# An adapter, LayerNorm and quantised feed-forward kernel: the input is loaded a second time with features on partitions, the projections get two PSUM sets each, and ScalarE normalises every block

### What does this kernel compute?

```python
Wd, bd, Wu, bu, g, b = (w[profile_ids] for w in (down_w, down_b, up_w, up_b, ln_g, ln_b))
z = relu(einsum('bsh,bhk->bsk', x, Wd) + bd)          # 256 -> 128
y = x + einsum('bsk,bkh->bsh', z, Wu) + bu            # 128 -> 256
c = (y - mean(y)) * rsqrt(var(y) + 1e-5) * g + b
c = act_qdq(c)                                        # int16, scale from max|c| of all tiles
up, gate = act_qdq(c @ qdq(w_up).T), act_qdq(c @ qdq(w_gate).T)      # 256 -> 768
o = act_qdq(act_qdq(gate * qdq16(sigmoid(gate))) * up)
out = x + o @ qdq(w_down).T                           # 768 -> 256
```

### Which lines change?

x comes in a second time, already with features on partitions, from the input `x_turned` (which the kernel read before only for the residual at the end) into `ubuf`, in the place that c of the same tile takes later. The transposes of x and the copies of their results go. The down projection alternates between banks 0 and 1, the up projection between banks 2-3 and 4-5, c is turned through banks 6 and 7. TensorE projects tile t+1 down ahead of projecting tile t up. ScalarE normalises all four blocks of every tile but the last, VectorE none of them. The steps of the gate weights on VectorE come one tile later, and the load of w_gate as well; down weights, up weights and bias have semaphores of their own.

```diff
--- before.py
+++ after.py
@@ -46,7 +46,6 @@
     HABS_AFTER_UMAX = {2: 19}
     ABS_ORDER = [*HABS_AFTER_COPY, *HABS_AFTER_UABS]
     TOP_AT = 3
-    ACT_BLOCKS = 3
 
 
     WARM = (7, 10, 10, 5, 9, 4)
@@ -122,11 +121,13 @@
         wd = [cut(gbuf, HC * K) for _ in range(T)]
         wu = [cut(gbuf, H) for _ in range(T)]
         bu = [cut(gbuf, H) for _ in range(T)]
-        xT = [cut(gbuf, TE) for _ in range(2)]
+        at[0] += 2 * TE
         xb = [cut(gbuf, TE) for _ in range(2)]
         ys = [cut(gbuf, TE) for _ in range(2)]
         yn = [cut(gbuf, TE) for _ in range(2)]
         zT = [cut(gbuf, S) for _ in range(2)]
+        xT = [ubuf[:, TE * t:TE * (t + 1)] for t in range(T)]
+        ZB, YB, CB = 0, 2, 6
         prows = cut(gbuf, K + 2 * H)[0:NPROF, :]
         NB = WN // BLOCK
         wscale = cut(gbuf, 3 * 2 * NB).rearrange("p (m k n) -> p m k n", m=3, k=2)
@@ -188,12 +189,15 @@
 
         ids_in, prow_in = sem("ids_in"), sem("prow_in")
         x_in = [sem(f"x_in{t}") for t in range(T)]
-        w_in = [sem(f"w_in{t}") for t in range(T)]
+        xT_in = [sem(f"xT_in{t}") for t in range(T)]
+        wd_in = [sem(f"wd_in{t}") for t in range(T)]
+        wu_in = [sem(f"wu_in{t}") for t in range(T)]
+        bu_in = [sem(f"bu_in{t}") for t in range(T)]
         wnat_in = [sem(f"wnat_in{m}") for m in range(3)]
         const_ok, hot_ok = sem("const_ok"), sem("hot_ok")
         pcol_ps, pcol_sb = sem("pcol_ps"), sem("pcol_sb")
         pow_ok, yn2_ok = sem("pow_ok"), sem("yn2_ok")
-        xT_ps, xT_sb, z_ps, z_sb, y_ps, y_sb = (sem(n) for n in ("xT_ps", "xT_sb", "z_ps", "z_sb", "y_ps", "y_sb"))
+        z_ps, z_sb, y_ps, y_sb = (sem(n) for n in ("z_ps", "z_sb", "y_ps", "y_sb"))
         xb_ok, stat_ok, mv_ok, var_ok, rstd_ok, yn_ok = (sem(n) for n in ("xb_ok", "stat_ok", "mv_ok", "var_ok", "rstd_ok", "yn_ok"))
         c_ps, c_sb, cmax_ok = sem("c_ps"), sem("c_sb"), sem("cmax_ok")
         wamax_ok, wscale_ok, wwhole_ok, wint_ok, wdeq_ok, wT_ps, wT_sb = (
@@ -243,7 +247,6 @@
         def _(sp):
 
             sp.dma_start(ids[:, :], profile.rearrange("(a t) -> a t", a=1).to_broadcast([NPROF, T])).then_inc(ids_in, 16)
-            sp.dma_start(xs[0], x_t[0]).then_inc(x_in[0], 16)
             sp.dma_start(prows[:, 0:K], down_b).then_inc(prow_in, 16)
             sp.dma_start(prows[:, K:K + H], ln_g).then_inc(prow_in, 16)
             sp.dma_start(prows[:, K + H:K + 2 * H], ln_b).then_inc(prow_in, 16)
@@ -251,12 +254,13 @@
             for t in range(T):
                 r = sp.value_load(ids[0:1, t:t + 1], min_val=0, max_val=NPROF - 1)
                 sp.dma_start(wd[t].rearrange("p (c k) -> p c k", c=HC),
-                             down_w[bass.ds(r, 1), :, :].rearrange("a (c p) k -> p (a c) k", p=P)).then_inc(w_in[t], 16)
-                sp.dma_start(wu[t], up_w[bass.ds(r, 1), :, :].rearrange("a k h -> k (a h)")).then_inc(w_in[t], 16)
-                sp.dma_start(bu[t], up_b[bass.ds(r, 1), :].to_broadcast([P, H])).then_inc(w_in[t], 16)
+                             down_w[bass.ds(r, 1), :, :].rearrange("a (c p) k -> p (a c) k", p=P)).then_inc(wd_in[t], 16)
+                sp.dma_start(wu[t], up_w[bass.ds(r, 1), :, :].rearrange("a k h -> k (a h)")).then_inc(wu_in[t], 16)
+                sp.dma_start(xs[t], x_t[t]).then_inc(x_in[t], 16)
+                sp.dma_start(bu[t], up_b[bass.ds(r, 1), :].to_broadcast([P, H])).then_inc(bu_in[t], 16)
                 if t + 1 < T:
-                    sp.dma_start(xs[t + 1], x_t[t + 1]).then_inc(x_in[t + 1], 16)
-                for m, (after, w) in enumerate(((0, w_gate), (T - 2, w_up), (T - 1, w_down))):
+                    sp.dma_start(xT[t + 1], x_turned[t + 1]).then_inc(xT_in[t + 1], 16)
+                for m, (after, w) in enumerate(((1, w_gate), (T - 2, w_up), (T - 1, w_down))):
                     if t == after:
                         sp.dma_start(wnat[m].rearrange("p (c k) -> p c k", k=w.shape[1]),
                                      w.rearrange("(c p) k -> p c k", p=P)).then_inc(wnat_in[m], 16)
@@ -303,7 +307,7 @@
             def add_bias(t):
 
                 pool.wait_ge(x_in[t], 16)
-                pool.wait_ge(w_in[t], 48)
+                pool.wait_ge(bu_in[t], 16)
                 if t >= 2:
                     pool.wait_ge(y_sb, t - 1)
                 pool.tensor_tensor(xb[t % 2].rearrange("p (q h) -> p q h", q=Q),
@@ -378,31 +382,18 @@
 
         @block.scalar
         def _(act):
-            def copy_xT(t):
-                act.wait_ge(xT_ps, t + 1)
-                if t >= 2:
-                    act.wait_ge(z_ps, t - 1)
-                act.activation(xT[t % 2], ps[:, 0:HC, :], ACT.Copy).then_inc(xT_sb, 1)
-
             def relu_z(t):
                 act.wait_ge(z_ps, t + 1)
                 if t >= 2:
                     act.wait_ge(y_ps, t - 1)
-                act.activation(zT[t % 2], ps[:, 2, :], ACT.Relu, bias=pcols[:, 0, t:t + 1]).then_inc(z_sb, 1)
+                act.activation(zT[t % 2], ps[:, ZB + t % 2, :], ACT.Relu, bias=pcols[:, 0, t:t + 1]).then_inc(z_sb, 1)
 
             def scale_c(t):
 
                 act.wait_ge(c_ps, t + 1)
                 for c in range(HC):
-                    act.activation(ubuf[:, TE * t + S * c:TE * t + S * (c + 1)], ps[:, 5 + c, :], ACT.Identity,
+                    act.activation(ubuf[:, TE * t + S * c:TE * t + S * (c + 1)], ps[:, CB + c, :], ACT.Identity,
                                    scale=pcols[:, 1 + c, t:t + 1], bias=pcols[:, 1 + HC + c, t:t + 1]).then_inc(c_sb, 1)
-
-            act.wait_ge(const_ok, 4)
-            act.activation(topi[:, :], half_neg[:, 0:1], ACT.Sigmoid).then_inc(table_ok, 1)
-            copy_xT(0)
-            act.wait_ge(pcol_ps, 1)
-            act.activation(pcols[:, :, :], ps[:, 7, 0:NPC * T].rearrange("p (n t) -> p n t", t=T), ACT.Copy).then_inc(pcol_sb, 1)
-            act.wait_ge(pcol_sb, 1)
 
             def normalise(t, blocks):
 
@@ -414,14 +405,21 @@
                                          scale=rstd[:, t % 2, q:q + 1], bias=nmr[:, t % 2, q:q + 1])
                 ins.then_inc(yn_ok, 1)
 
+            act.dma_start(xT[0], x_turned[0]).then_inc(xT_in[0], 16)
+            act.wait_ge(const_ok, 4)
+            act.activation(topi[:, :], half_neg[:, 0:1], ACT.Sigmoid).then_inc(table_ok, 1)
+            act.wait_ge(pcol_ps, 1)
+            act.activation(pcols[:, :, :], ps[:, 7, 0:NPC * T].rearrange("p (n t) -> p n t", t=T), ACT.Copy).then_inc(pcol_sb, 1)
+            act.wait_ge(pcol_sb, 1)
+
+            relu_z(0)
             for t in range(T):
-                relu_z(t)
+                if t + 1 < T:
+                    relu_z(t + 1)
                 if t >= 2:
                     scale_c(t - 2)
-                if t + 1 < T:
-                    copy_xT(t + 1)
                 if t >= 1:
-                    normalise(t - 1, range(ACT_BLOCKS))
+                    normalise(t - 1, range(Q))
             scale_c(T - 2)
             normalise(T - 1, range(Q // 2))
             scale_c(T - 1)
@@ -625,15 +623,14 @@
                 dve.wait_ge(xb_ok, t + 1)
                 if t >= 2:
                     dve.wait_ge(yn_ok, t - 1)
-                    dve.wait_ge(yn2_ok, t - 1)
                 if t < T - 1:
-                    dve.tensor_tensor(ys[s], ps[:, 3:5, :].rearrange("p a n -> p (a n)"), xb[s], ALU.add).then_inc(y_sb, 1)
+                    dve.tensor_tensor(ys[s], ps[:, YB + 2 * s:YB + 2 * s + 2, :].rearrange("p a n -> p (a n)"), xb[s], ALU.add).then_inc(y_sb, 1)
                     dve.wait_ge(y_sb, t + 1)
                 for q in range(Q):
                     if t == T - 1 and q % 2 == 0:
 
                         dve.wait_ge(y_ps, T + q // 2)
-                        dve.tensor_tensor(ys[s][:, H * q:H * (q + 2)], ps[:, 3 + q // 2, :], xb[s][:, H * q:H * (q + 2)],
+                        dve.tensor_tensor(ys[s][:, H * q:H * (q + 2)], ps[:, YB + 2 * s + q // 2, :], xb[s][:, H * q:H * (q + 2)],
                                           ALU.add).then_inc(y_sb, 1)
                         dve.wait_ge(y_sb, T + q // 2)
                     dve.bn_stats(stats[:, s, q, :], ys[s][:, H * q:H * (q + 1)]).then_inc(stat_ok, 1)
@@ -644,11 +641,9 @@
                 dve.wait_ge(mv_ok, t + 1)
                 dve.tensor_scalar(nmean[:, s, :], mv[:, s, :, 0], -1.0, None, ALU.mult)
                 dve.tensor_scalar(rstd[:, s, :], mv[:, s, :, 1], LN_EPS, None, ALU.add).then_inc(var_ok, 1)
-                gate_weights(t)
+                gate_weights(t - 1)
                 if t >= 3:
                     take_cmax(t - 3)
-                if t < T - 1:
-                    normalise(t, range(ACT_BLOCKS, Q))
             normalise(T - 1, range(Q // 2, Q))
             for t in range(T - 3, T - 1):
                 take_cmax(t)
@@ -824,46 +819,37 @@
             pe.wait_ge(const_ok, 4)
             keep_clock(WARM[0])
 
-            def transpose_x(t):
-                pe.wait_ge(x_in[t], 16)
-                if t >= 1:
```

(46 more changed lines are left out.)

### What did one profiled run look like?

How to read it: one execution, slowest core, us unless ns; L and a number is a source line. 1 busy time by engine, 2 the same in 40 slices (tenths; PEclk the granted TensorE clock), 3 DMA queues, 4 the chain that set the end, 5 groups by cost and what they waited for, 6 DMA issues and landing times. The chain is left out here.

```text
span 377.9 us, 3146 instructions
## 1 busy us (share of the span) xinstructions
PE 321.7 (85%) x958; PEld 167.3 (44%) x958; DVE 273.2 (72%) x325; ACT 197.3 (52%) x180; POOL 100.5 (27%) x62
## 2 busy tenths in 40 slices
PE   7987686899999999999999999940017999999997
PEld 6655463844444444444444334410016444444445
DVE  0397999999996657569996889988798855555111
ACT  2354765613332433419999987888984433333300
POOL 0456635103940000023000006829991000000000
PEclk9898999999999999999999999995555999999999
DMA  5994000000000000000423300053460033333221
GB/s 158 370 330 174 1 0 1 2 2 0 0 0 0 0 0 0 2 1 42 196 95 167 167 0 0 2 203 131 167 254 24 1 111 111 111 111 107 85 87 56
DMA packets 11581, 30.85 MB, mean 82 GB/s; under 512 B 1048, under 2 KB 6960, under 8 KB 10800
## 3 DMA queue, kind: packets, MB, share of 16 engines
q1 hardware_dynamic: 11568, 30.70, 22.3%
HBM read 20.21 MB, written 10.49 MB: 81 GB/s over the span
## 5 line engine op out<-in xcount | busy, mean ns | idle before, releaser
L921 PE MATMUL ps<-ubuf,wuT 128*128 (+1 forms) x192 | 84.0, 594 | 0.9 <-ACT ubuf L464 0.9
L921 PE MATMUL ps<-ubuf,gbuf 128*128 128x512 f32 (+1 forms) x192 | 83.1, 593 | 0.7 <-DVE ubuf L668 0.7
L966 PE MATMUL ps<-ubuf,wdT 128*128 128x512 f32 x168 | 74.0, 603 | 1.0 <-ACT ubuf L532 1.0
L921 PEld LDWEIGHTS ps<-ubuf,wuT 128*128 128x128 f32 x192 | 35.9, 190 | 47.3 <-issue 44.6
L441 ACT ACTIVATE gbuf<-ps 128x1024 f32 (+1 forms) x24 | 24.6, 1023 | 60.8 <-PE ps L921 60.8
L921 PEld LDWEIGHTS ps<-ubuf,gbuf 128*128 128x128 f32 x192 | 36.1, 190 | 44.9 <-issue 44.4
L966 PEld LDWEIGHTS ps<-ubuf,wdT 128*128 128x128 f32 x168 | 32.5, 194 | 41.9 <-issue 41.4
L554 DVE TENSOR_REDUCE mx<-gbuf (+1 forms) x24 | 28.7, 1214 | 20.4 <-ACT gbuf L441 20.4
L822 PE MATMUL ps<-ident 128*128 128x128 f32 x90 | 15.6, 343 | 29.7 <-DVE mx L769 28.0
L351 POOL TENSOR_SCALAR gbuf<-gbuf,sc 128x3072 int16<-128x3072 f32 x8 | 22.6, 2825 | 58.1 <-DVE sc L574 55.8
L791 DVE SCALAR_TENSOR_TENSOR gbuf<-ps,sc,gbuf 128x1024 f32<-128x1024 f32 x7 | 9.0, 1284 | 38.8 <-PE ps L966 38.8
(11 more groups left out here) (94 smaller groups left out, 428.5 us busy)
## 6 DMA issues: line engine op xcount, KB each, us to landing
up_spill<-ubuf SPq DMA_DIRECT2D x4, 1536.0 KB, 5.0
gbuf<-in_x SPq DMA_DIRECT2D x8, 512.0 KB, 6.1
gbuf<-in_x_turned SPq DMA_DIRECT2D x8, 512.0 KB, 3.7
out<-gbuf SPq DMA_DIRECT2D x7, 512.0 KB, 2.9
ubuf<-up_spill SPq DMA_DIRECT2D x2, 1536.0 KB, 7.9
gbuf<-up_spill SPq DMA_DIRECT2D x4, 768.0 KB, 5.4
gbuf<-in_L_cond_down_w SPq DMA_DIRECT2D x8, 128.0 KB, 4.2
gbuf<-in_L_cond_up_w SPq DMA_DIRECT2D x8, 128.0 KB, 4.3
```

The lines of the kernel that those rows point to most:

```text
L921: ins = pe.matmul(ps[:, j, :], wT[:, I * c + P * j:I * c + P * (j + 1)], ubuf[:, bass.ds(TE * position + S * c, S)], start=c == 0, stop=c ...
L966: ins = pe.matmul(ps[:, 2 * s + c, :], wdT[:, H * j + P * c:H * j + P * (c + 1)], oq32[s][:, S * j:S * (j + 1)], start=j == 0, stop=j == I ...
```

### What were the times without the change?

| | before |
|---|---|
| median of 3 runs | 380.08 us (378.67 to 381.53) |
| profiled execution | 379.64 us, span 377.9 us, mean granted TensorE clock 0.937 |
| busy: PE, DVE, ACT, POOL | 321.7, 273.2, 197.3, 100.5 us |
| DMA moved | 30.85 MB, 22.3% of 16 engines' span on the main queue |
| adds of x and projection on DVE, tiles 0 to 6, and first half of tile 7, start | 15.81, 23.39, 31.79, 40.18, 47.12, 54.07, 61.01, 65.95 us |
| first gate matmul (L921) | 77.78 us |

### Did it help?

Faster: a run takes 2.4% less time than it did.

The kernel after took 371.34 us (median of 4 runs, 368.68 to 373.06) against 380.5 us before: ratio 0.9758, 95% interval 0.9716 to 0.9799, faster by 2.4% or 9.2 us. 368.5 us with a range of 365 to 373 was predicted. A run over 1.5% above the fastest of its kernel counts as slow and stays out of the ratios; the only one is of 373.42 us, in the last experiment.

The account below looks back on a forecast made before the run. VectorE's block beside GpSimd's bias add set 6.95 us a tile; afterwards a two-tile loop, 4.9 a tile. A gain of 7.7 us by the fifth add, 12 with later tiles, less about 0.5, gave 368.5 us, range 365 to 373.

Parts of the forecast that it names:

- terms for VectorE's tile: Late tile on VectorE: add 1.21, statistics 1.41, aggregation and small operations about 0.6, maximum 1.21, wait 0.29, block 2.41 us.
- The new period: Late tiles: a loop over two tiles of about 9.8 us with handovers sets the pace, 4.9 us a tile.
- one gain of 12 us: First stage: 7.7 us won up to the fifth add, 12 with the later tiles.
- Term 1: Front: first add at about 15 us (15.81 before), second at 20 (23.39), waiting for 4.2 MB more of loads.
- Term 2: Middle: weight quantisation stays on VectorE, one tile later; fifth add near 39.5 us (47.12 before).
- Term 3: End of the stage: about 0.5 us goes back, as ScalarE has four blocks of tile 6 ahead of the last tile.
- The way to the other side: Late loads keep TensorE at half clock, its 4.5 us become 9 a tile for six tiles, 392 us; slower given 0.02.

Follow-up runs that it names:

- the last experiment: The kernel after with the load of the gate weights (768 KB) issued behind the loads of tile 2 instead of tile 1; 370.99 us, ratio to before 0.9779.

### Why was the prediction right in the main and wrong in three terms?

**Main cause: VectorE no longer normalises a block beside GpSimd's bias add.** Before, each late tile took 6.95 us, 2.41 of them in one VectorE block that took 0.32 us with GpSimd idle, since it ended only 0.16 us behind a bias add that GpSimd had just begun. In tile 6, where no bias add stands beside it any more, the same block took 0.41 us in the kernel before:

```profile
65.62 0.41 DVE L614 TENSOR_SCALAR gbuf<-gbuf,ubuf 128x256 f32<-128x256 f32 x1 [0.29 <-POOL ubuf L334]
```

The prediction named this block as the limit. Its terms for VectorE's tile add up to 7.1 us, not 6.95, as neighbouring rows overlap a little; nothing hangs on that. Both directions of the test agree: the kernel before with only these blocks moved to ScalarE took 370.8 us (0.9781 of before, 0.9733 to 0.9829), level with the whole change at 371.34; the whole change with only this block put back took 381.94 us (1.0027 of before, 0.9998 to 1.0056), and its tiles were 6.95 us apart again. That the block was long because of the bias add rests on these rows alone; no run kept the block on VectorE and moved the bias add. The Trainium skill, page "SBUF — State Buffer", section "Who interferes with whom", says of the SBUF port pair that VectorE and GpSimd share that, where a VectorE instruction runs in a two-port mode, the one that issues first holds the pair for the whole instruction and the other fully blocks; `tensor_scalar` is among the forms that can. The block of 2.41 us, begun 0.09 us behind a bias add of 2.34 us, agrees with it.

**The new period was right.** With the block gone, a loop over two tiles (up projection, mean and variance, GpSimd's power, four blocks, transposes) was forecast to set the pace, 9.8 us or 4.9 a tile. Measured: adds of tiles 4, 5 and 6 at 43.04, 47.72 and 52.66 us, 4.7 and 4.9 apart. The loop closes in the rows: behind the add of tile 4 its blocks start at 47.67, its transposes at 49.80, the up projection behind them at 50.73, and the add of tile 6, which VectorE waits for, at 52.66; from tile 4 to tile 7 13.9 us against 14.6 forecast and 18.8 before.

**The rest of the change brought nothing that the medians show, which the prediction did not say.** It counted TensorE's missing transposes and the second PSUM sets into one gain of 12 us with the block. The kernel before with ScalarE's blocks alone has a period of 5.50 us, so the second sets and the missing transposes are worth 0.6 to 0.8 us a late tile. At tile 4 that kernel is still ahead (42.23 against 43.04 us), at tile 7 just behind (57.48 against 56.91), and its first gate matmul came earlier (70.28 against 71.36), but with TensorE at full clock in the tail, which the profile of the kernel after did not have.

**Term 1, the front: second add (tile 1) forecast at 20 us, measured 22.15.** The forecast counted 4.2 MB more of loads, but too early a landing. The down projection of tile 2, which stands ahead of the up projection of tile 1, started at 18.43 to 18.70 us in four kernels that differ in the tail, the warm-up or VectorE's block, and at 19.26 in a fifth; with the 768 KB of gate weights issued behind tile 2's loads it started at 15.99 and the second add at 19.71. The first add, forecast at 15 us, came at 18.07, because the first two down projections ran at half speed (3.78 and 3.75 us against 1.96). That cost nothing: with more warm-up ahead of them it came at 15.71, and the second add at 22.41. The half speed of the second one differs between profiles: with no more warm-up it ran at full speed in those of three other kernels.

**Term 2, the middle: fifth add (tile 4) forecast at 39.5 us, measured 43.04**, 1.4 us more than the 2.15 us that were already lost. The prediction took the steps of the weight quantisation as VectorE's time only. Two of these steps, passes of 1.75 us, stand beside GpSimd's power, which takes 2.45 us instead of 1.02 (so it did in the kernel before, 2.46 us at 26.68 and at 35.07 us); the chain through ScalarE's blocks waits, and TensorE, idle for 3.60 us meanwhile, then works at half its clock (granted 0.50 from 37.6 to 42.4 us): transposes 1.97 instead of 1.06, up projection 3.62 instead of 1.89. That is 4.1 us of the 13.54 between the adds of tiles 2 and 4, and 9.5 are left. Without the two passes the kernel took 367.92 us (366.86 to 371.95), and this distance was 11.23 us: the power took 1.02, TensorE's half clock, which came there too behind 2.36 us of idle time, cost 1.75 us, and 9.5 are left again. In the profiles of three more kernels that keep the passes the distance was 12.6 to 12.7 us, as fewer of these matmuls fell into the half clock; taking off the same two terms leaves 9.5 in each. So the power's wait is 1.4 us of this distance and the half clock 1.7 to 2.6, and the half clock does not hang on the power's wait alone. The Trainium skill, page "TensorE: Matmul & The Clock Gate", section "What's actually happening", has the slow clock as the default state that activity releases; the fall behind an idle time of 3.60 us, as here, agrees.

**Term 3, the tail: 0.5 us forecast to be lost, measured 2.6** (14.45 us from the first half add of the last tile to the first gate matmul, 11.83 before). The prediction looked at ScalarE's order; it cost 0.2 us (ScalarE's last blocks start at 61.89 us, VectorE's at 61.71). TensorE's queue, in part at half clock, was the cause: the turning of the gate weights and 20 records of warm-up stand ahead of the last transposes, whose data now come sooner. The weight load of these transposes began at 65.42 us, 2.45 behind the end of ScalarE's last block (62.97); before it was 0.05. With the warm-up but at full clock (in the profile of a kernel with four more warm-up matmuls in the front) the tail took 12.79 us, so the half clock was 1.7 of the 2.6; without the warm-up it took 12.0, so the queue was 0.8, and ScalarE's order is the 0.2 that are left. Whether the half clock falls into the tail differs between profiles: of five kernels with ScalarE's blocks and this warm-up, three show 12.8 us and two 14.5 (the kernel after and the one without the two passes). No time was gained by the removal of the warm-up (371.1 us).

**What covered part of the misses.** The number lies inside the range with some luck: of the 11.5 us that the first stage was forecast to win, the profile shows 6.4. The three terms put the first gate matmul at 71.36 us where the forecast implies about 66. The output projection gave 1.7 us: before, TensorE was granted 0.50 for its first 3.1 us, after 1.00. The windows of the kernel before and of the kernel after:

```profile
290.88:294.00 3.12, 3.12 (x4) 1.47 (x5) 3.12 (x5) 2.98 (x5) 0.00 (x0) 0.50 0.00 0
```

```profile
284.17:288.00 3.83, 3.83 (x9) 1.79 (x10) 3.83 (x6) 3.07 (x6) 0.00 (x0) 1.00 0.00 0
```

The change does not touch this stage. In the profiles of eight kernels it took 85.3 to 85.4 us four times, with a granted clock of 1.00 in its first 3 us, and 87.0 to 88.4 us four times, with 0.50 or 0.71 there. The kernel after is on the first side and the kernel before on the second; whether that depends on when the stage starts is open. So is how much of the 9.2 us between the medians is the first stage: the profiles say 6.4 with TensorE at half speed in the tail, and 8.7 in the profile of a kernel that differs by four warm-up matmuls in the front and ran its tail at full clock (first gate matmul at 69.08).

**The way to the other side** (loads that keep TensorE at half clock for whole tiles, forecast at 392 us) did not come: half clock struck in the front, in one tile of the middle and in the tail, not in the even stretch, where the windows from 45 to 60 us show 1.00.

### What carries over to other kernels?

Look for an instruction whose time depends on its neighbour: here a block of 0.32 us was 2.41 us long on the engine that set the pace, and moving it to an engine with time to spare was worth the whole gain that the medians show, with an edit of a few lines instead of a new load, new PSUM sets and a new order. When a pipeline's limit becomes a loop over two tiles, add up two tiles: a delay of any engine in the loop, and a half clock inside it, counts in full, while a delay that a later load or queue covers counts for nothing. Fixed filler work on TensorE should be placed anew when what stands behind it comes sooner.

### What did the runs show of the hardware that was not expected?

- GpSimd's power of 128x4 values took 2.45 us when VectorE had begun a 1.75 us pass over two SBUF inputs 0.17 us ahead of it, and 1.02 us beside a reduction; so the wait goes both ways. VectorE's add, with one input in PSUM, took 1.23 us inside a bias add of GpSimd (52.66 us, behind 52.26) and lost nothing.
- The first down projection, behind 14 warm-up records and 10 records with 8 columns, took 3.78 us in the kernel after, and 1.98 us with 8 more warm-up records of 128x128 ahead. In the first 16 us of the kernel after the granted clock reads 1.00 although these matmuls ran at half speed, so there the row's duration has to be read.
- The same output stage, unchanged in all kernels, took 85.3 us with a granted clock of 1.00 at its start and up to 88.4 us with 0.50 there, and runs of one kernel spread over up to 5.5 us with mean clocks of 0.935 to 0.949. Gains of 1 to 3 us in an early stage could not be seen in the medians of four or five runs.
